# Degree histogram with digits of 64 and 50, 40 degree bins, and five window batches, in the preparation of a graph network kernel

### What does this kernel compute?

```python
def _pna_layer(h, src, dst, Mw, Mb, Uw, Ub, bn_g, bn_b, mix_w, mix_b):
    N = h.shape[0]
    msg = jnp.concatenate([h[src], h[dst]], axis=-1) @ Mw.T + Mb
    deg = jax.ops.segment_sum(jnp.ones((msg.shape[0],), msg.dtype), dst, num_segments=N)
    s1 = jax.ops.segment_sum(msg, dst, num_segments=N)
    s2 = jax.ops.segment_sum(msg * msg, dst, num_segments=N)
    mx = jax.ops.segment_max(msg, dst, num_segments=N)
    mn = jax.ops.segment_min(msg, dst, num_segments=N)
    degc = deg[:, None]
    mean = s1 / degc
    var = jax.nn.relu(s2 / degc - mean * mean)
    std = jnp.sqrt(var + STD_EPS)
    agg = jnp.concatenate([mx, mn, std, var], axis=-1)
    logd = jnp.log(deg + 1.0)[:, None]
    h_neigh = jnp.concatenate([agg, agg * (logd / DELTA), agg * (DELTA / logd)], axis=-1)
    u = jnp.concatenate([h, h_neigh], axis=-1) @ Uw.T + Ub
...
src_sl = jnp.concatenate([src, loops])
dst_sl = jnp.concatenate([dst, loops])
h = feat
for l in range(NUM_LAYERS):
    h = _pna_layer(h, src_sl, dst_sl, Mw[l], Mb[l], Uw[l], Ub[l], bn_g[l], bn_b[l], mix_w[l], mix_b[l])
...
x = _layernorm(x + h, axis=-1)
```

### What was edited?

- The digits of `dst` are its low 6 bits (64 values) and the rest (50 values), so a chunk compares 64 + 50 values where it compared 128 + 25. The histogram is a 64 x 50 table: even and odd columns are the lower and the upper half of a tile's 128 nodes.
- TensorE puts the halves together: each product of the prefixes is now two, one for each half, and a new pair of products moves the degrees themselves into 128 x 25. VectorE reads them from PSUM.
- There are 40 bins where there were 64, handled in two pieces of 20 where there were four of 16.
- The comparison with the bins comes ahead of the scan for the starts.
- The windows are handled in five batches (3, 4, 5, 6 and 7 tiles) where there were four (7, 6, 6, 6), and the first batch's shifts come ahead of the scans over the bins.
- GpSimd makes two more constant matrices.

```diff
@@ -81,6 +81,7 @@
     EP, EC = 125, E // 125
     HC = 25
     HCH = EC // HC
+    H = P // 2
     assert EC == HC * HCH and HCH == 17
     PLAN, BEYOND = slot_plan(N, E, T)
     KW = PLAN[T - 1]
@@ -133,10 +134,11 @@
     SHIFTS = [(16, KW), (8, KW + 7), (4, KW + 3), (2, KW + 1), (1, KW)]
     RW = D + KW + 4
     NODE, DEG, ARCS, START = (KW + i for i in range(4))
-    BATCHES = [(0, 7), (7, 13), (13, 19), (19, T)]
+    BATCHES = [(0, 3), (3, 7), (7, 12), (12, 18), (18, T)]
     SP_LEN = STRIDE * (NW - 1) + WL
-    BINS = 64
-    BB = BINS // 4
+    BINS = -(-(KW + 4) // 4) * 4
+    BB = BINS // 2
+    assert BB * T <= 512
     GW = 4
     GROUPS, own_slots, shared_slots = [], [], []
     TOP_SHARED = len(SHARED[T - 1])
@@ -232,7 +234,6 @@
         row_i = sb("row_i", [P, T], I32)
         bits_i = sb("bits_i", [P, 5, T], I32)
         delta_i = sb("delta_i", [P, T], I32)
-        sample = sb("sample", [P, T])
         node_nat = sb("node_nat", [P, T])
         arcs_nat = sb("arcs_nat", [P, T])
         index = sb("index", [P, T, KW + 4], I32)
@@ -282,10 +283,14 @@
         before_f = carve(P)
         ones_b = carve(P // 2).bitcast(BF16)
         before_b = carve(P // 2).bitcast(BF16)
+        before_up = carve(P)[0:H, :]
+        move_up = carve(P)[0:H, :]
+        sample = carve(2 * T)[0:H, :]
+        halves = carve(2 * T)[0:H, :]
 
         carve = carver(G_flat, R * GW * W)
-        hot_lo = carve(P * HC)[0:EP, :].bitcast(BF16).rearrange("p (b j c) -> p b j c", b=2, c=HC)
-        hot_hi = carve(T * HC)[0:EP, :].bitcast(BF16).rearrange("p (b j c) -> p b j c", b=2, c=HC)
+        hot_lo = carve(H * HC)[0:EP, :].bitcast(BF16).rearrange("p (b j c) -> p b j c", b=2, c=HC)
+        hot_hi = carve(2 * T * HC)[0:EP, :].bitcast(BF16).rearrange("p (b j c) -> p b j c", b=2, c=HC)
         dst_i = carve(EC)[0:EP, :].bitcast(I32)
         digit_i = carve(2 * EC)[0:EP, :].bitcast(I32).rearrange("p (b c) -> p b c", b=2)
         digit_b = carve(EC)[0:EP, :].bitcast(BF16).rearrange("p (b c) -> p b c", b=2)
@@ -494,7 +499,7 @@
             return slice(t0 * P, (t0 + nt) * P)
 
         def over_bins(ap):
-            return ap.rearrange("p (q f) -> p q f", q=4)
+            return ap.rearrange("p (q f) -> p q f", q=2)
 
 
         @block.sync
@@ -616,6 +621,7 @@
             g.memset(ones_b[:, :], 1.0)
             g.memset(before_b[:, :], 0.0)
             g.memset(ones_f[:, :], 1.0)
+            g.memset(move_up[:, :], 0.0)
             g.memset(ones_d[:, :], 1.0 / D)
             g.memset(wide[:, :], 0.0)
             g.memset(centre[:, :], -1.0 / D)
@@ -652,6 +658,10 @@
                             base=0, pattern=[[-1, P]], channel_multiplier=1)
             g.affine_select(out=before_f[:, :], in_=ones_f[:, :], compare_op=ALU.is_gt, fill=0.0,
                             base=0, pattern=[[1, P]], channel_multiplier=-1)
+            g.affine_select(out=before_up[:, :], in_=ones_f[0:H, :], compare_op=ALU.is_gt, fill=0.0,
+                            base=-H, pattern=[[1, P]], channel_multiplier=-1)
+            g.affine_select(out=move_up[:, :], in_=move_up[:, :], compare_op=ALU.not_equal, fill=1.0,
+                            base=H, pattern=[[-1, P]], channel_multiplier=1)
             g.affine_select(out=before_b[:, :], in_=before_b[:, :], compare_op=ALU.is_gt, fill=-1.0,
                             base=0, pattern=[[1, P]], channel_multiplier=-1).then_inc(s_const, 1)
             g.memset(place[:, 1, :], 1.0).then_inc(s_const, 1)
@@ -759,7 +769,7 @@
         @block.tensor
         def _(pe):
             mm = nc.tensor.matmul
-            cnt = ps[:, 0, 0:T]
+            cnt = ps[0:H, 0, 0:2 * T]
 
             def count(b, first, last, cnt=cnt):
                 for c in range(HC):
@@ -767,16 +777,22 @@
                              start=first and c == 0, stop=last and c == HC - 1)
                 return ins
 
+            def of_halves(into, lower, upper, counts):
+
+                both = counts[:, :].rearrange("p (t a) -> p a t", a=2)
+                mm(into, lower, both[:, 0, :], start=True, stop=False)
+                return mm(into, upper, both[:, 1, :], start=False, stop=True)
+
             pe.wait_ge(s_digits, 1)
-            count(0, True, True, ps[:, 1, 0:T]).then_inc(s_hist, 1)
+            count(0, True, True, ps[0:H, 1, 0:2 * T]).then_inc(s_hist, 1)
             pe.wait_ge(s_digits, 2)
             count(1, True, False).then_inc(s_hist, 1)
             pe.wait_ge(s_digits, 3)
             count(0, False, False).then_inc(s_hist, 1)
             pe.wait_ge(s_const, 4)
             pe.wait_ge(s_smp, 1)
-            mm(ps[:, 2, 0:T], before_f[:, :], sample[:, :], start=True, stop=True)
-            mm(ps[:, 2, 32:32 + T], ones_f[:, :], sample[:, :], start=True, stop=True).then_inc(s_spre, 1)
+            of_halves(ps[:, 2, 0:T], before_f[0:H, :], before_up[:, :], sample)
+            of_halves(ps[:, 2, 32:32 + T], ones_f[0:H, :], ones_f[0:H, :], sample).then_inc(s_spre, 1)
             with pe.Fori(0, (HCH - 5) // 2) as i:
                 pe.wait_ge(s_digits, 2 * i + 4)
                 count(1, False, False).then_inc(s_hist, 1)
@@ -788,12 +804,13 @@
             count(0, False, True).then_inc(s_hist, 1)
 
             pe.wait_ge(s_deg, 1)
-            mm(ps[:, 1, 0:T], before_f[:, :], deg[:, :], start=True, stop=True)
-            mm(ps[:, 1, 32:32 + T], ones_f[:, :], deg[:, :], start=True, stop=True).then_inc(s_pre, 1)
+            of_halves(ps[:, 1, 0:T], before_f[0:H, :], before_up[:, :], halves)
+            of_halves(ps[:, 1, 32:32 + T], ones_f[0:H, :], ones_f[0:H, :], halves)
+            of_halves(ps[:, 1, 64:64 + T], ident[0:H, :], move_up[:, :], halves).then_inc(s_pre, 1)
             pe.wait_ge(s_bins, 1)
-            hb = hot_bin[:, :, :].rearrange("p (q b) t -> p q (b t)", q=4)
-            for q in range(4):
-                mm(ps[:, q, 0:BB * T], before_b[:, :], hb[:, q, :], start=True, stop=True)
+            hb = hot_bin[:, :, :].rearrange("p (q b) t -> p q (b t)", q=2)
+            for q in range(2):
+                mm(ps[:, 2 + q, 0:BB * T], before_b[:, :], hb[:, q, :], start=True, stop=True)
                 ins = mm(ps[:, 4 + q, 0:BB * T], ones_b[:, :], hb[:, q, :], start=True, stop=True)
             ins.then_inc(s_places, 1)
 
@@ -1250,8 +1267,8 @@
             TT, TS, STT = v.tensor_tensor, v.tensor_scalar, v.scalar_tensor_tensor
 
             dve.wait_ge(s_dst, 16)
-            ch.step(TS(digit_i[:, 0, :], dst_i[:, :], P - 1, None, ALU.bitwise_and))
-            ch.step(TS(digit_i[:, 1, :], dst_i[:, :], 7, None, ALU.logical_shift_right))
+            ch.step(TS(digit_i[:, 0, :], dst_i[:, :], H - 1, None, ALU.bitwise_and))
+            ch.step(TS(digit_i[:, 1, :], dst_i[:, :], 6, None, ALU.logical_shift_right))
             ch.wait()
             ch.step(v.tensor_copy(digit_b[:, :, :].rearrange("p b (s j) -> p b s j", j=HC),
                                   digit_i[:, :, :].rearrange("p b (j s) -> p b s j", j=HC)))
@@ -1262,15 +1279,15 @@
             def hots(b, at):
                 lo = digit_b[:, 0:1, bass.ds(at, HC)]
                 hi = digit_b[:, 1:2, bass.ds(at, HC)]
-                TT(hot_lo[:, b, :, :], digits[0:EP, :, :], lo.to_broadcast([EP, P, HC]), ALU.is_equal)
-                TT(hot_hi[:, b, :, :], digits[0:EP, 0:T, :], hi.to_broadcast([EP, T, HC]),
+                TT(hot_lo[:, b, :, :], digits[0:EP, 0:H, :], lo.to_broadcast([EP, H, HC]), ALU.is_equal)
+                TT(hot_hi[:, b, :, :], digits[0:EP, 0:2 * T, :], hi.to_broadcast([EP, 2 * T, HC]),
                    ALU.is_equal).then_inc(s_digits, 1)
 
             hots(0, 0)
             hots(1, HC)
             ch.step(v.memset(small[:, 1, :], 1.0))
             dve.wait_ge(s_hist, 1)
-            v.tensor_copy(sample[:, :], ps[:, 1, 0:T]).then_inc(s_smp, 1)
+            v.tensor_copy(sample[:, :], ps[0:H, 1, 0:2 * T]).then_inc(s_smp, 1)
             hots(0, 2 * HC)
             dve.wait_ge(s_hist, 2)
             hots(1, 3 * HC)
@@ -1295,22 +1312,22 @@
             hots(0, (HCH - 1) * HC)
             dve.wait_ge(s_hist, HCH)
             dve.wait_ge(s_smp, 1)
-            TT(deg[:, :], ps[:, 0, 0:T], sample[:, :], ALU.add).then_inc(s_deg, 1)
-            dve.wait_ge(s_deg, 1)
-
-            ch.step(STT(key_b[:, :], deg[:, :], float(BINS - 2), real[:, :], ALU.min, ALU.add))
-            ch.wait()
+            TT(halves[:, :], ps[0:H, 0, 0:2 * T], sample[:, :], ALU.add).then_inc(s_deg, 1)
 
             dve.wait_ge(s_pre, 1)
-            ch.step(v.tensor_tensor_scan(small[:, 2, :], small[:, 1, :], ps[:, 1, 32:32 + T], 0.0, ALU.mult, ALU.add))
-            ch.wait()
-            ch.step(TT(small[:, 3, :], small[:, 2, :], ps[:, 1, 32:32 + T], ALU.subtract))
-            ch.wait()
-            ch.step(TT(start[:, :], small[:, 3, :], ps[:, 1, 0:T], ALU.add))
+            ch.step(STT(key_b[:, :], ps[:, 1, 64:64 + T], float(BINS - 2), real[:, :], ALU.min, ALU.add))
```

(93 more changed lines are left out.)

### Where does the old version spend its time?

The page is one execution under the profiler, slowest core; times in us unless marked ns, Lnnn a source line. Parts: engine busy times, 40 slices in busy tenths (PEclk is TensorE's granted clock), DMA queues, the critical chain, the costliest instruction groups (busy, mean ns, idle before and its releaser), DMA issues. The chain is left out here.

```text
span 1755.9 us, 10439 instructions
## 1 busy us (share of the span) xinstructions
PE 661.6 (38%) x2160; PEld 390.1 (22%) x2160; DVE 1095.5 (62%) x2164; ACT 456.4 (26%) x1024; POOL 1238.4 (71%) x1358
## 2 busy tenths in 40 slices
PE   5631442422323481434333223282332423322275
PEld 5421221211212240212122112131221211211132
DVE  8825667666656755567656556655567756655654
ACT  0116222222212155212121111146221212111135
POOL 7667777777777717777777777717777777777725
PEclk9965767666567695666666666695676666666688
DMA  5176444344343324443333333325444333333311
GB/s 69 46 193 180 124 120 114 105 108 109 108 111 106 106 91 132 121 119 116 106 109 108 108 110 107 105 66 151 115 121 121 105 108 108 105 111 108 105 40 37
DMA packets 97108, 190.19 MB, mean 108 GB/s; under 512 B 30792, under 2 KB 56984, under 8 KB 97040
## 3 DMA queue, kind: packets, MB, share of 16 engines
q0 software_dynamic: 59968, 160.78, 32.4%
q1 hardware_dynamic: 37077, 28.77, 6.1%
HBM read 168.75 MB, written 17.75 MB: 106 GB/s over the span
## 5 line engine op out<-in xcount | busy, mean ns | idle before, releaser
L741 POOL DMA_INDIRECT G<-p_by_rank,index x774 | 736.7, 952 | 306.6 <-issue 233.1
L1460 DVE TENSOR_TENSOR ps<-ps,G 128x1024 f32<-128x1024 f32 (+3 forms) x222 | 250.2, 1127 | 445.0 <-DMA G<-p_by_rank,index 197.9
L741 POOL DMA_INDIRECT G<-p_by_node,index x387 | 368.2, 951 | 122.5 <-issue 115.8
L920 PE MATMUL ps<-wide_ident,agg 128*128 128x128 f32 x288 | 80.2, 434 | 925.1 <-ACT agg L1115 918.0
L935 PE MATMUL ps<-w_u_sb,aggT 128*128 128x384 f32 x576 | 275.9, 638 | 0.0
L920 PEld LDWEIGHTS ps<-wide_ident,agg 128*128 128x128 f32 x288 | 51.4, 216 | 955.0 <-ACT agg L1115 947.9
L935 PEld LDWEIGHTS ps<-w_u_sb,aggT 128*128 128x128 f32 x576 | 158.2, 275 | 139.7 <-issue 110.6
L1108 ACT ACTIVATE msq<-tot,rdeg 128x128 f32<-128x128 f32 x75 | 30.1, 401 | 589.4 <-DVE tot L1682 573.2
L1462 DVE TENSOR_TENSOR ps<-ps,G 128x512 f32<-128x512 f32 (+3 forms) x222 | 141.4, 637 | 0.0
L1461 DVE TENSOR_TENSOR ps<-ps,G 128x512 f32<-128x512 f32 (+3 forms) x222 | 141.4, 637 | 0.0
L932 PE MATMUL ps<-w_own,hT 128*128 128x384 f32 x144 | 105.1, 832 | 0.0
(11 more groups left out here) (280 smaller groups left out, 1258.8 us busy)
## 6 DMA issues: line engine op xcount, KB each, us to landing
G<-p_by_rank,index POOLq DMA_INDIRECT x774, 2.8
p_by_rank<-base SPq DMA_DIRECT2D x18, 512.0 KB, 3.5
G<-p_by_node,index POOLq DMA_INDIRECT x387, 2.8
p_by_node<-G SPq DMA_DIRECT2D x6, 514.0 KB
w_u_sb<-in_w_u SPq DMA_DIRECT2D x3, 768.0 KB, 4.1
x_r<-rows_by_rank SPq DMA_DIRECT2D x1, 1600.0 KB, 9.3
G<-shared_rows SPq DMA_DIRECT2D x12, 53.0 KB
windows<-src_pad SPq DMA_DIRECT2D x1, 624.8 KB, 15.3
```

Source lines behind the costliest of these rows:

```text
L741: g.indirect_dma_start(G[:, n % R, j, 0:w], None, table, bass.IndirectOffsetOnAxis(ap=named, axis=0))\
L920: ins = nc.tensor.transpose(ps[:, 2, i * D:(i + 1) * D], agg[:, t % 2, i * D:(i + 1) * D], ident[:, :])
L1460: TT(run[:, 0:nk, :], run[:, 0:nk, :], G[:, n % R, 0:nk, 0:2 * D], ALU.add)
```

### How long did it take before?

| | before |
|---|---|
| time, median of 3 runs (lowest to highest) | 1759.96 us (1758.79 to 1760.34) |
| the profiled execution: its own time, its span | 1757.54 us, 1755.9 us |
| busy share of GpSimd, VectorE, TensorE, ScalarE | 71%, 62%, 38%, 26% |
| mean granted clock of TensorE | 0.69 |
| first, last start of a window gather (GpSimd) | 23.91, 67.23 us |
| first, last start of a row scatter (GpSimd) | 78.75, 110.32 us |
| first gather of the first layer (GpSimd) | 116.14 us |
| first addition of the first layer (VectorE) | 153.14 us |

### What happened to the run time?

Run time went up by 0.78%.

The changed kernel takes 1773.07 us (1771.99 to 1774.46) where the kernel before takes 1759.83 us on the same chip: a ratio of 1.0078, 95% interval 1.0067 to 1.0089. It is 13.2 us slower; 13 us faster was forecast. Its profiled execution took 1774.07 us, with a span of 1772.4 us.

A forecast was written before the change was run, and what follows sets the result against it. VectorE's chain to the first row scatter was taken to set the time, with 25 back-to-back GpSimd scatters behind it. Scatters starting some 15 us earlier, less 1.5 us of gaps, gave about 13 us off: 1747 us, range 1743 to 1752.5.

The forecast's parts named there:

- The step that failed: TensorE's histogram products: halved weights were expected to outweigh the doubled streamed columns, so that TensorE keeps up with VectorE; no size given.
- The histogram's term: VectorE's histogram comparisons: a chunk at about 1.7 us instead of about 2.2, so 17 chunks give back 9 us.
- Joining the halves: Putting the histogram's two halves together after its sum: about 1.7 us more on the chain.
- The work over the bins: Scans, two products and reduction on VectorE with shorter bins: 7 us instead of 11, so 4 less.
- The first batch: VectorE's work from the ranks to the first scatter: 3 us instead of 7.5.
- The gaps between scatters: GpSimd's scatters: batches of four and five tiles cost VectorE more than GpSimd's batch before, so 1.5 us of gaps.
- The first batch's shifts ahead of the ranks: VectorE's chain before the ranks: the first batch's shifts add another 1.8 us there.
- The last gathers of windows on GpSimd: Window gathers, ending at 68.8 us before, would end with the first scatter at 63.5 us, starting earlier.
- The way to the other side: TensorE's product past 2.2 us a chunk, sample delayed, gathers hold up the tail: time near 1758 us; slower 0.02.

### Why was the prediction wrong?

**The main cause.** The kernel got 13.2 us slower (1759.83 to 1773.07 us, ratio 1.0078) because the histogram's products load 64 weight columns instead of 128, and such a load is slow on this chip. A product went from 74 to 134 ns, so 25 of them take 3.35 us a chunk, where VectorE needs 1.8 us in the changed kernel and needed 2.2 us in the old one. The histogram was summed at 73.06 us instead of 53.85 us. With the same table padded by 64 columns of zeros, so that each load is 128 columns wide (beside it only the filling with zeros, once, and the rows of zeros in the result are new), a product took 94 ns, the histogram was summed at 56.68 us and the time was 1755.62 us, 1.9 us under that of the kernel before in the same runs. With 127 columns a product took 261 ns, so it is the full width that counts and not the number. With 64 weight columns and 25 streamed ones in place of 50 it stayed at 134 ns, so the streamed columns don't make it slow. The granted clock was 1.00 through the histogram in each of these runs.

The Trainium skill, page "TensorE: Matmul & The Clock Gate", section "Weight-path perf modes", states this condition: fast weight load applies when the number of weights is 128 and the type isn't FP32. These bf16 loads agree with it, 94 ns a product at 128 columns and 261 ns at 127. The same page's section "LDWEIGHTS (loading the stationary operand)" puts a load at its columns over 1.2 in ns, an estimate of 53 ns for 64 and 106 ns for 127; here the products that those loads pace took 134 and 261 ns, and the measurement decides. The prediction drew on neither.

**The step that failed.** The prediction said: "I expect halved weights to outweigh the doubled columns, so that it keeps up". That the shorter comparisons would take 9 us off VectorE's work was worked out from its own rows and came true: they were busy for 31.9 us instead of 40.8. But TensorE was busy for 1.85 of the 2.2 us of each old chunk, which left it 0.36 us of room. Whoever shortens the engine in front of one with so little room must know the second engine's new time from a row of that shape. There was none for 64 columns, and the prediction put no number on TensorE's side: it took for granted that fewer weight columns load faster. The histogram's term was forecast at -9 us and measured +19.2 us, 28 us apart; 1747 plus 28 is 1775 us, close to the 1773 measured.

**The other terms.** Most of them held, some only roughly. Joining the halves was put at 1.7 us more and took 1.7. The work over the bins (scans, two elementwise operations, reduction) was put at 7 us instead of 11 and took 6.95. The first batch was to need 3 us behind the ranks instead of 7.5; the first scatter started 3.7 us behind them, where it had been 7.7. The gaps between scatters were put at 1.5 us and came to 1.3.

One term missed in the kernel's favour. The first batch's shifts ahead of the ranks were put at 1.8 us more; they took 1.9, but VectorE had waited 1.96 us for TensorE's products there before, and that wait was gone. From the prefixes to the scans' start it was 4.6 us after and 4.7 before, so on balance they cost nothing. The sum was also added up loosely: 9, 4 and 4.5 us off, 1.7 and 1.8 on, come to 14.0 us, where the prediction said some 15. Neither explains a kernel that got slower.

That these gains are real shows where the old histogram was put back and all the rest of the change kept: the first scatter started at 69.79 us instead of 78.75, and the kernel took 1750.21 us against 1757.49 us (ratio 0.9956, interval 0.9940 to 0.9973). The last gathers of windows on GpSimd, which the prediction had ending with the first scatter, ended 1 us before that scatter. Its reason, that they would start earlier, was wrong: they started at 28.07 us in the changed kernel and at 25.06 us with full loads, against 23.91 us before, as VectorE waited 3.4 and 2.4 us for the sample's products and prefixes on TensorE, where it had waited 0.6.

**The way to the other side.** The prediction named the engine: TensorE's product doesn't get faster with 64 weight columns, grows with the 50 streamed ones, and the histogram gains nothing. It still stopped near 1758 us, and gave slower a chance of 0.02. Its reason for the growth wasn't the one measured, as 25 and 50 streamed columns took the same 134 ns, and the gathers didn't hold up the scatters either (the last ended at 68.3 us, the first scatter started at 91.49). That a load of half the columns could cost more than the whole had no place in it, and the range was set as if TensorE's new time were known. Even without the slow load the digits lose: at 128 weight and 50 streamed columns the chunk's products take 2.35 us, more than the whole old chunk, and the kernel took 1755.62 us, where the old histogram with the rest of the change took 1750.21.

**What stays open.** The loads here read bf16 values 50 bytes apart in each partition. Whether the 2.0 ns a column of a narrow load, or the 20 ns that 25 more streamed columns cost at full width, come from that spacing wasn't tried. Nor do the runs part the width of the load from the rows of the result, since a product with 127 weight columns also writes 127 of PSUM's 128 partitions; that it is the load is read from its own rows, whose mean is 146 ns at 128 columns, 362 at 127 and 235 at 64.

### What carries over to other kernels?

Keep the stationary operand of many small bf16 products at the full 128 columns, with zeros if need be; here, at 50 streamed columns, the padding took a product from 134 to 94 ns. Before work is moved from a busy engine to the one behind it, set the second engine's time for the new shape against the room that it has; if no row has that shape, the range must say so. Parts of a change that act one behind the other on one chain can be timed apart: here the bins, the order and the batches gained 7.3 us, and the histogram lost about 20 (an estimate: the 13.2 us that the whole change cost, and the 7.3 us that it gained without it).

### What was not expected of the hardware?

- A weight load of 127 or 64 columns is slower than one of 128: 261 and 134 ns a product, against 95 ns at the same 50 streamed columns. Between the two narrow widths a column costs about 2.0 ns.
- With 64 weight columns, 25 and 50 streamed columns both took 134 ns. With 128 they didn't take the same: 74 and 95 ns.
- GpSimd's window gathers were shorter the longer VectorE waited: a mean of 1501 ns before, 1316 ns in the changed kernel, and 1022 ns with 127 columns, where VectorE stood still for 4.7 us between the comparisons of two chunks. In the kernel before, the gathers took 1.9 us each while VectorE compared, and 1.0 us from the end of its last comparison on (GpSimd's, VectorE's and again GpSimd's timeline). No run changed the comparisons alone, so this is read from the timing and not shown as the cause.

```profile
50.46 1.90 POOL L663 DMA_INDIRECT base<-windows,row_i  x1 [0.31 <-issue]
...
51.41 0.49 DVE L1266 TENSOR_TENSOR G<-base,G 125x625 bf16<-125x625 bf16 x1
...
52.66 1.00 POOL L663 DMA_INDIRECT base<-windows,row_i  x1 [0.30 <-issue]
```
